# One sampling wait shortened, two absolute values on VectorE, and the mask of the Gram chain moved, in a convolution, attention and expert kernel

**Profile.** One profiled execution on the slowest core, in us unless ns is written; L12 is line 12 of the kernel. 1 busy time (PEld: TensorE's weight loads), 2 busy tenths in 40 slices (PEclk: granted clock), 3 DMA queues, 4 the chain that ended last, 5 costly groups with the idle time before them and its releaser, 6 DMA issues.

```text
span 83.3 us, 2342 instructions
## 1 busy us (share of the span) xinstructions
PE 74.9 (90%) x980; PEld 59.9 (72%) x980; DVE 44.5 (53%) x136; ACT 38.7 (46%) x100; POOL 1.7 (2%) x9
## 2 busy tenths in 40 slices
PE   4999999999359999999999899999989998989950
PEld 4869988988248885878657788978764686677830
DVE  0177569997259996565435623526366235543120
ACT  4212369198958484794515254250342128244110
POOL 7000000000000000000000000000000000000000
PEclk9999999999995699999999999999999999999999
DMA  1899999100000000000000000000000000000004
GB/s 6 299 295 423 413 386 340 35 0 0 0 0 8 0 4 8 0 12 0 8 0 0 0 0 8 0 0 0 0 0 8 0 0 0 0 0 0 0 19 131
DMA packets 2033, 5.00 MB, mean 60 GB/s; under 512 B 452, under 2 KB 1252, under 8 KB 1892
## 3 DMA queue, kind: packets, MB, share of 16 engines
q1 hardware_dynamic: 1732, 4.36, 14.5%
q10 hardware_dynamic: 288, 0.46, 1.5%
HBM read 4.56 MB, written 0.26 MB: 58 GB/s over the span
## 4 chain that ended last, share of the span: by engine, by line
PE 71%; ACT 12%; DVE 6%; DMA 4%; issue 2%; DVEq 0%
PE bank L817 8%; PE bank L795 8%; PE bank L761 7%; PE bank L917 6%; PE bank L907 5%; PE bank L748 5%; DMA x_in<-in_x 4%; PE bank L945 3%; PE bank L837 3%; PE bank L886 3%; PE bank L925 3%; ACT wts L582 3%; ACT gn_t L574 3%; PE bank L953 2%; ACT hat L563 2%
## 5 line engine op out<-in xcount | busy, mean ns | idle before, releaser
L322 DVE TENSOR_TENSOR hats<-hat 128x576 f32<-128x576 f32 x16 | 11.2, 748 | 0.1
L795 PE MATMUL bank<-table,hats 128*128 128x128 f32 x72 | 10.4, 294 | 0.0
L582 ACT COPY wts<-bank 128x384 f32<-128x384 f32 x24 | 10.1, 491 | 0.6 <-PE bank L795 0.3
L817 PE MATMUL bank<-wts,gn_t 64*32 64x96 f32 x384 | 7.8, 261 | 2.2 <-ACT off_t L569 2.2
L795 PEld LDWEIGHTS bank<-table,hats 128*128 128x128 f32 x72 | 8.5, 150 | 1.2 <-DVE hats L322 0.3
L817 PEld LDWEIGHTS bank<-wts,gn_t 64*32 64x32 f32 x384 | 5.9, 113 | 3.8 <-ACT off_t L569 2.5
L761 PE MATMUL bank<-gn_pad,w_off 128*72 128x128 f32 x72 | 8.6, 273 | 0.0
L761 PEld LDWEIGHTS bank<-gn_pad,w_off 128*72 128x72 f32 x72 | 7.9, 144 | 0.5 <-DVE gn_pad L275 0.5
L588 ACT COPY samp<-bank 96x384 f32<-96x384 f32 x8 | 3.8, 476 | 5.9 <-PE bank L817 5.9
L743 PE MATMUL bank<-warm 128*128 128x256 f32 x14 | 4.9, 527 | 1.1 <-POOL warm L231 1.1
L331 DVE COPY samp<-bank 96x384 f32<-96x384 f32 x8 | 4.4, 549 | 2.3 <-PE bank L817 2.3
(11 more groups left out here) (118 smaller groups left out, 115.2 us busy)
## 6 DMA issues: line engine op xcount, KB each, us to landing
v_d<-in_v_d SPq DMA_DIRECT2D x1, 2048.0 KB, 10.2
q_t<-in_q_t SPq DMA_DIRECT2D x1, 512.0 KB, 5.5
w<-in_w SPq DMA_DIRECT2D x2, 256.0 KB, 8.4
table<-in_table SPq DMA_DIRECT2D x1, 436.5 KB, 5.1
w_off<-in_w_off ACTq DMA_DIRECT2D x1, 324.0 KB
x_in<-in_x SPq DMA_DIRECT2D x2, 128.0 KB, 3.8
table<-in_table SPq DMA_DIRECT2D x1, 172.0 KB, 3.6
gate_w<-in_gate_w SPq DMA_DIRECT2D x1, 128.0 KB, 9.1
```

The costliest lines, as they stand in the source:

```text
L322: dve.tensor_tensor(hats[:, n % HB, :, h * WP:(h + 1) * WP].rearrange("p k (r q) -> p k r q", r=WR), v[:, :, 0:WR].unsqueeze(3).broadcast_ ...
L582: act.copy(wts[:, n % 2, i * KS * P:(i + 1) * KS * P], ring[i][:, 0:KS * P]).then_inc(s["evac"], 1)
L795: mm = pe.transpose(ring[ky][:, kx * P:(kx + 1) * P], hats[:, n % HB, ky * KS + kx, :], ident)
L817: mm = pe.matmul(smp_ps[(2 * n + h) % 3][ky * C:(ky + 1) * C, 0:KS * P] .rearrange("p (k t) -> p k t", k=KS)[:, :, cols], gn_t[g][rows, ch ...
```

**Old kernel.**

| | us |
|---|---|
| median of 3 runs (84.97 to 85.53) | 85.15 |
| the profiled execution, its own time | 85.11 |
| its span, first to last instruction | 83.3 |
| PE busy | 74.9 |
| DVE busy | 44.5 |
| ACT busy | 38.7 |
| POOL busy | 1.7 |

**Reference program.**

```python
x = x + _L0_conv_ref(_gn(x), L0_conv_w_off, L0_conv_b_off, L0_conv_w_dcn)   # deformable 3x3 convolution
t = _to_tokens(x)                                                           # (8, 256, 32)
t = t + _L1_attn_ref(_ln_t(t), L1_attn_v_matrix, L1_attn_q_matrix)          # 4 layers, 8 heads, no softmax
t = t + _L1_ffn_ref(_ln_t(t), ...)                                          # 16 experts, the 8 best tokens of each
x = _from_tokens(t, x)
```

```python
y = base_y[None] + dy
xc = base_x[None] + dx
return v00 * (1 - wy) * (1 - wx) + v01 * (1 - wy) * wx + v10 * wy * (1 - wx) + v11 * wy * wx
```

```python
Attn = jnp.einsum('bni,ij,bmj->bnm', Z, Q, Z)
values = jnp.einsum('ij,bnj->bni', V, Z)
return jnp.einsum('bnm,bmi->bni', Attn, values) / n
```

**Patch.**

1. `sample(1)` waits for one offset copy instead of four.
2. The two absolute values of group 1 are taken off ScalarE and made by VectorE, as max(-d, d) with one `scalar_tensor_tensor` over 128 x 720, linked, right ahead of the `tensor_scalar` that was there.
3. ScalarE copies `ga` out of PSUM without the mask (6 copies), in the place of VectorE's masked product. VectorE multiplies the next Gram matrix by the mask for both groups; ScalarE's three copies for group 0 are gone. `step` is still masked, so the blocks on the diagonal come out the same.
4. On TensorE in the last layers `gate_bias(0)` and `center(1, 0)` move, and both halves of `chain_move(2, 1)` come behind `chain_next(2, 1)`.

```diff
             def hat_values(g, h):
 
-                i = g * HALVES + h
-                dve.wait_ge(s["abs"], i + 1)
+                if g == 0:
+                    dve.wait_ge(s["abs"], h + 1)
+                else:
+                    dve.wait_ge(s["dist"], 2 * (HALVES + h + 1))
+                    link(dve.scalar_tensor_tensor(out=hat[g][:, h], in0=hat[g][:, h], scalar=-1.0, in1=hat[g][:, h],
+                                                  op0=ALU.mult, op1=ALU.max))
                 dve.tensor_scalar(hat[g][:, h], hat[g][:, h], 1.0, 1.0, ALU.min, ALU.subtract).then_inc(s["hat"], 1)
...
-            def chain_gram(l, g):
-                dve.wait_ge(s["ga_mm"][g], l + 1)
-                dve.tensor_tensor(ga[g][:], rep_ps[g][:, P:2 * P], at["same_image"],
-                                  ALU.mult).then_inc(s["ga_done"][g], 1)
-
             def chain_next(l, g):
                 dve.wait_ge(s["next_mm"][g], l + 1)
-                dve.tensor_copy(gram[g][:], chain_ps[g][:, 2 * P:3 * P]).then_inc(s["gram_done"][g], 1)
+                dve.tensor_tensor(gram[g][:], chain_ps[g][:, 2 * P:3 * P], at["same_image"],
+                                  ALU.mult).then_inc(s["gram_done"][g], 1)
...
-            def chain_next(l, g):
-                act.wait_ge(s["next_mm"][g], l + 1)
-                act.copy(gram[g][:], chain_ps[g][:, 2 * P:3 * P]).then_inc(s["gram_done"][g], 1)
+            def chain_gram(l, g):
+                act.wait_ge(s["ga_mm"][g], l + 1)
+                act.copy(ga[g][:], rep_ps[g][:, P:2 * P]).then_inc(s["ga_done"][g], 1)
...
             windows(1)
-            magnitude(1, 0)
             keep_offsets(1, 0)
             weights(2)
-            magnitude(1, 1)
             keep_offsets(1, 1)
...
                 if n == 1:
-                    pe.wait_ge(s["off_done"], G * HALVES)
+                    pe.wait_ge(s["off_done"], 1)
...
                 chain_part(2, 1)
-                center(1, 0)
+                gate_bias(0)
                 chain_step(2, 1)
                 chain_gram(2, 1)
+                center(1, 0)
+                chain_next(2, 1)
                 chain_move(2, 1, 0)
-                chain_next(2, 1)
                 chain_move(2, 1, 1)
                 chain_heads(3, 1)
-                gate_bias(0)
                 chain_part(3, 1)
```

More of the change, by code:

```diff
@@ L492, in _ @@
                 chain_step(0, 0)
-                chain_gram(0, 0)
+                chain_next(0, 0)
                 ln_variance(0, 1)
@@ L498, in _ @@
                 chain_step(1, 0)
-                chain_gram(1, 0)
+                chain_next(1, 0)
                 for k in range(LAYERS - LEAD):
@@ L503, in _ @@
                     chain_step(k, 1)
-                    chain_gram(k, 1)
                     chain_part(l, 0)
@@ L508, in _ @@
                     if l < LAYERS - 1:
-                        chain_gram(l, 0)
+                        chain_next(l, 0)
                     else:
@@ L513, in _ @@
                 chain_step(2, 1)
-                chain_gram(2, 1)
                 ln_variance(1, 0)
@@ L677, in _ @@
             with nc.body("act_near1", valid_engines=[act.engine]):
+                chain_gram(0, 0)
                 ln_square(0, 1)
-                chain_next(0, 0)
                 ln_root(0, 1)
@@ L683, in _ @@
                 chain_repeat(1, 0)
+                chain_gram(1, 0)
                 z_copy(0, 1)
@@ L686, in _ @@
                 chain_repeat(0, 1)
-                chain_next(1, 0)
                 chain_move(1, 0)
@@ L693, in _ @@
                         chain_repeat(l, 0)
+                    chain_gram(k, 1)
+                    if l < LAYERS - 1:
+                        chain_gram(l, 0)
                     chain_heads(k + 1, 1)
@@ L697, in _ @@
                     if l < LAYERS - 1:
-                        chain_next(l, 0)
                         chain_move(l, 0)
+                chain_gram(2, 1)
                 ln_square(1, 0)
```

**Estimate beforehand.** The prediction took VectorE, running without a pause beside TensorE's wait, as what limits the convolution's gain. Terms of -1.55, +0.17 and +0.18 gave -1.20 us on the profiled 85.11, hence 83.9 us, range 83.2 to 84.9.

**Effect.** New time over old: 0.9891, so faster.

The changed kernel takes 84.42 us in the median of 21 runs (83.62 to 85.4), the kernel before in the same measurement 85.44 us (84.48 to 86.4). The ratio is 0.9891, with a 95% interval from 0.9869 to 0.9914: 0.9 us faster, 0.7 to 1.1. Every ratio in this document leaves out the executions that took over 1.5% more than the fastest of their kernel. The profiled execution took 83.72 us, of which 81.9 are its span, against 85.11 and 83.3 before.

The account below looks back on a forecast made before the run.

Parts of the forecast that it names:

- VectorE is the bound of the convolution stage: Up to contract(0): VectorE runs without a pause from 23.72 us, so what arrives is what VectorE and TensorE have both gained.
- The length of the new instruction: VectorE's scalar_tensor_tensor over 720 elements: 895 ns from the slope of two rows, taken as 0.90 us, bounds 0.54 to 1.1.
- Term 1: Convolution stage: contract(0) starts at 29.82 instead of 31.37 us, -1.55 us.
- The wait of 2.22 us: TensorE ahead of sample(1): the stall is split into pieces, not gone, with VectorE as its cause.
- The register load: Behind contract(0), ahead of VectorE's sum x1: an uncounted load, taken as costing nothing, 0.2 us as upper bound.
- Term 2: Layer 0 of group 0, beside group 1's layer norm: masking on VectorE delays ln_variance; +0.17 us, between 0 and 0.28.
- Term 3: Last layers: the later center delays ln_variance, chain_next and chain_part(3, 1); +0.18 us, between -0.1 and +0.3.
- The full recovery: Rival, convolution stage: the whole stall comes back, contract(0) at 27.63, 3.7 us earlier, total 81.8 us; chance 0.02.
- The fast instruction: Rival, VectorE's absolute values: the new instruction takes 0.54 us, twice 0.36 less, total 83.2 us; chance 0.10.
- The clock on the path: Rival, TensorE behind contract(0): the clock falls again, costing 1.5 us, total 85.4 us; chance 0.10.

Follow-up runs that it names:

- e4_chain: Kernel before with change 3 alone (ga copied by ScalarE, next Gram matrix masked by VectorE), TensorE's list as before: ratio 1.0014 to before.
- e1_wait: Kernel before with change 1 alone, sample(1) waiting for one offset copy instead of four: ratio 0.9941 to before.
- e7_nextfirst: Changed kernel with chain_next(2, 1) moved ahead of ln_variance(1, 0) on VectorE: ratio 0.9866 to before.
- k4_bits: Kernel before with changes 1 and 2, absolute value by clearing the sign bit, 4 warm-up matmuls instead of 7: ratio 0.9740 to before.
- e2_abs: Kernel before with change 2 alone, absolute values of group 1 on VectorE, the four-copy wait kept: ratio 0.9810 to before.
- e3_both: Kernel before with changes 1 and 2, attention left as before: ratio 0.9860 to before.
- e6_notail: Changed kernel with change 4 undone, TensorE's list of the last layers as before: ratio 0.9819 to before.
- k2_wait: Kernel before with change 1 and 4 warm-up matmuls instead of 7: no ratio given; sample(0) to contract(0) took 12.38 us.
- e9_wait2: Kernel before with change 1 alone, measured again beside other runs of before: ratio 0.9949 to before.
- k1_before: Kernel before with 4 instead of 7 warm-up matmuls: median 85.73 us, ratio 0.9989 to before.
- k3_after: Changed kernel with 4 instead of 7 warm-up matmuls: ratio 0.9855 to before.
- e8_best: Kernel before with changes 1 and 2, absolute value by clearing the sign bit, 7 warm-up matmuls: median 83.15 us, ratio 0.9754 to before.

**Why the prediction came out as it did.**

The forecast was 83.9 us, 1.20 less than before; measured are 0.9 less (0.7 to 1.1) in the ratio of many runs, and 1.39 between the two profiled executions. The median of 84.42 us lies 0.5 above the forecast: 0.3 because the median of before is 85.44 over 21 runs and was 85.15 over the three that the forecast started from, and the rest because the gain is smaller (1.0 between the medians). Its steps:

**VectorE is the bound of the convolution stage: shown.** Change 1 alone moves `sample(1)` by 2.3 us and `contract(0)` by 0.62; change 2 alone gives the whole of the stage's gain; a faster absolute value passes on all of its 0.74 us. The prediction places the dip in slices 14 and 15; counted from one, the digits 5 and 6 of the clock line are slices 13 and 14, and nothing rests on it.

**The length of the new instruction: right.** 900 ns against 895 from the slope of two rows. The Trainium skill (VectorE: DVE Perf Modes, Why `tensor_tensor` can't do 2×_2P or 4×) says that a second tensor takes the read port that two elements a cycle would need. The runs agree with it: 900 ns with two sources, and 526 ns for the int32 form with one.

**Term 1, -1.55 us: -1.71** between the profiled executions (12.99 to 11.28). The 0.16 more lie mostly in starts that overlap: VectorE starts the first absolute value 0.09 ahead of the end of the distances (18.37 + 1.84 - 20.12), and the second one 0.08 ahead of the end of the instruction in front of it, where the sum had set them end to end. So the last `hat_values` starts 4.25 us behind `sample(0)` and not 4.36, and 0.11 of the 0.16 is there.

**The error that matters is in what this term was subtracted from.** Beside the 0.98 us that VectorE gains, the sum took 0.19 + 0.38 = 0.57 us of slack: 0.19 ahead of the copy of unit 3, and all but 0.06 of the 0.44 behind it. That slack was there only because the profiled execution of before had fallen to half rate: in e4_chain, which has the long wait and no dip, `contract(0)` comes 0.62 us earlier. A mean clock of that size stands in a third of the runs (19 of 55). In an execution without the dip the stage of before takes 12.37 us and the gain is 1.09, the 0.98 of VectorE and the 0.11 of the overlaps. With a third and two thirds the gain is 1.3 us in the mean, and after the loss behind it 0.9: (1/3) x 1.71 + (2/3) x 1.09 - 0.41 = 0.89. The ratio says the same, but that agreement is no proof, as the part on what stays open shows. The prediction took one execution's clock for the kernel's, and no term of its sum priced the executions without the dip.

**The wait of 2.22 us.** The prediction said that it would be split and not saved, with VectorE as its cause; the pieces are 0.60, 0.41 and 0.90 us. It said more weakly than the runs do how little the wait itself matters: nothing in this stage without the dip (e4_chain against e1_wait). `sample(1)` starts at 21.39 us, 3.19 behind `sample(0)`; 21.6 to 21.8 was said, 3.2 to 3.4 behind it.

**The register load: nothing.** VectorE's sum waits 0.33 us for TensorE at 31.04, so the load was covered.

**Term 2, +0.17 us: +0.14** at `gram_start(1)` in the changed kernel (15.54 against 15.40), +0.12 with change 3 alone.

**Term 3, +0.18 us: +0.27**, from `gram_start(1)` to `chain_part(3, 1)` (17.09 against 16.82). The mechanism is shown by e7_nextfirst. The size was off in the estimate of when `center` would start: 1.74 us behind `chain_part(2, 1)` (59.21 - 57.47; before it was 0.59) and not 1.5, so the 0.9 us for `gate_bias`, `chain_step` and `chain_gram` was 0.24 too short; 0.1 of it came back, since `center` took 0.61 us and not 0.71.

**The rivals.** The full recovery (81.8 us) didn't come. The fast instruction came only in another form, in k4_bits. The clock on the path: none of the changed kernel's 21 runs has a mean clock like 0.98; five have 0.992 to 0.995. In e2_abs, whose profile has a mean clock of 0.995, the loss lies from 79.2 us on, behind the last matmul, where it costs nothing:

```profile
79.20:82.10 2.90, 0.00 (x0) 0.00 (x0) 0.00 (x0) 0.30 (x1) 0.00 (x0) 0.86 0.32 102
```

(length, busy time of PE, PEld, DVE, ACT, POOL, then the granted clock.) That the same is true of the changed kernel's five was not seen. They took 84.81 to 85.40 us, 0.4 to 1.0 above the median. The four profiles with a mean clock of 0.994 to 0.997 (e2_abs, e3_both, e6_notail, k4_bits) all have a late start or slow first products and the loss behind the last matmul, so a late start can explain the five as well. This isn't shown, and k2_wait had slow first products and a mean clock of 1.00.

**What stays open.** Change 1 alone measures 0.5 us faster, twice (0.9941 and 0.9949, each with an upper end of 0.998), while the stages explain 0.62 us in a third of the executions, 0.2 us, just at the end of both intervals. Three things on record don't fit the account by the dip. First, the 19 runs of before with the low mean clock are not 0.62 us longer than the other 36: their mean is 85.46 us against 85.30. The shortest of the 19 took 85.09 us and the shortest of the 36 took 84.45, which fits a price of 0.6; but only 11 of the 36 are under 85.09, so the others must lose time elsewhere. A late start would do it. Second, where the mean clock was above 0.99, change 1 alone gives 0.7 us in the medians of both measurements (84.46 against 85.14, 84.85 against 85.53), where the stage says nothing. Third, 5 of its 22 runs have a clock of 0.98, though their kernel has no wait of 2.2 us at `sample(1)`: one of e1_wait took 85.69 us (the others 84.46 in the median), four of e9_wait2 took 85.65 to 86.35 us (the others 84.85). Over all ten runs the mean of e9_wait2 is 85.41 us against 85.49. Where the clock fell in those five isn't known. It looks like the prediction's rival of a fall on the path, in the kernel with change 1 alone and in none of the 21 runs of the changed one. Only one execution of a kernel has a trace, so none of the three can be settled here.

**What to carry to other kernels.**

Before a wait is booked as a gain, look for the engine that goes on without a gap beside it: what arrives is what that engine gains, and the wait comes back in pieces. When a stretch at half clock stands in the one profiled execution, look at the mean clock and the times of the other runs before its price goes into a sum. When a block is moved on one engine, write down when each of its outputs reaches the next engine's list, and put the one that others wait for first there.

**What the runs showed of the hardware.**

- A wait of TensorE of 2.2 us was followed by a stretch at 1.2 GHz in two profiled executions (before and k1_before, mean clock 0.978 and 0.980) and not in a third with the same wait (e4_chain, 1.00); 19 of 55 runs of before show a mean clock near 0.975, the rest 1.0. The Trainium skill (TensorE: Matmul & The Clock Gate, Part 1) says that the gate's timing is free-running and doesn't begin with the kernel; that the same instructions meet a fall in one execution and none in another agrees with it.
- The pace of the first matmuls differs too. With all 14 warm-up instructions the first product of offsets stood anywhere from 5.92 to 7.23 us. That is 1.3 us, about as much as the runs of one kernel differ, but whether it is most of their spread wasn't measured.
- At the start the granted clock of the records doesn't tell the two paces apart. In k1_before it reads 1.00 while 26 matmuls take 4.8 us, and in k3_after the same 26 take 2.8, with the DMA engines as busy in both:

```profile
6.30:11.10 4.80, 4.79 (x26) 4.79 (x27) 1.71 (x9) 1.23 (x4) 0.00 (x0) 1.00 1.06 427
```
```profile
6.30:9.10 2.80, 2.80 (x26) 2.70 (x27) 1.68 (x9) 1.19 (x4) 0.00 (x0) 1.00 1.07 438
```

4.86 to 2.84 us is a factor of 1.7, and so is `sample(2)` of before in the stretch at clock 0.50 (1.52 us, the row below) to `sample(3)` at full clock (0.90 us). That the clock was low here as well is the likely reading, and no record shows it.

```profile
26.55 1.52 PE L817 MATMUL bank<-wts,gn_t 64*32 64x96 f32 x48
```

- Behind eight warm-up matmul instructions in the place of fourteen, the first 24 products took 4.76 us or more in three of four profiles (k1_before, k2_wait, k4_bits) and 2.84 in the fourth; behind fourteen they took 2.79 to 2.84 in all ten.
- On VectorE over 128 x 720 elements, max(-d, d) with two fp32 sources took 900 ns, and clearing the sign bit with one int32 source 526 ns (e8_best).
